# Two units at a time in the attention loop of a fused attention and feed-forward kernel

**Profile.** How to read it: one execution, slowest core, us unless ns; L and a number is a source line. 1 busy time by engine, 2 the same in 40 slices (tenths; PEclk the granted TensorE clock), 3 DMA queues, 4 the chain that set the end, 5 groups by cost and what they waited for, 6 DMA issues and landing times.

```text
span 179.4 us, 3850 instructions; the slowest of 8 cores (176.4 to 179.4 us)
## 1 busy us (share of the span) xinstructions
PE 166.9 (93%) x1389; PEld 139.1 (77%) x1389; DVE 134.7 (75%) x247; ACT 120.3 (67%) x245; POOL 89.3 (50%) x164
## 2 busy tenths in 40 slices
PE   7889799959999998999989999999999999999973
PEld 6566498849998996898867777788888888887763
DVE  0799875899279595899133789799899898868772
ACT  3435885425596799999391439899899888875210
POOL 3084681599999501514110976877867811000440
PEclk9999969987999999999999999999999999999999
DMA  4999900596063450060006300000000000000002
GB/s 91 337 251 331 334 24 0 177 250 274 0 239 84 164 221 0 4 234 0 4 0 234 117 0 5 1 1 6 2 5 3 7 5 1 5 3 4 0 32 84
DMA packets 4210, 15.85 MB, mean 88 GB/s; under 512 B 480, under 2 KB 1248, under 8 KB 2784
## 3 DMA queue, kind: packets, MB, share of 16 engines
q1 hardware_dynamic: 4192, 15.62, 26.8%
HBM read 15.02 MB, written 0.52 MB: 87 GB/s over the span
## 4 chain that ended last, share of the span: by engine, by line
PE 51%; DVE 15%; POOL 14%; ACT 13%; issue 3%; DMA 2%; SPq 0%; DVEq 0%; POOLq 0%; ACTq 0%
PE banks L393 17%; PE banks L595 9%; PE banks L619 8%; PE banks L634 8%; POOL kr L1149 4%; POOL rbuf L1141 4%; POOL kr L1146 3%; ACT w2h L720 3%; DVE stats L906 2%; DMA small_sb<-in_small 2%; PE banks L503 2%; POOL x L1220 2%; PE banks L449 2%; ACT kst L767 1%; PE banks L665 1%
## 5 line engine op out<-in xcount | busy, mean ns | idle before, releaser
L1048 DVE TENSOR_REDUCE nmx<-banks 128x1 f32<-128x512 f32 x64 | 40.8, 682 | 5.1 <-PE banks L595 5.1
L845 ACT ACTIVATE wt<-banks 128x512 f32<-128x512 f32 x64 | 34.8, 596 | 6.9 <-PE banks L619 6.2
L595 PE MATMUL banks<-kst,qst 128*128 128x512 f32 x64 | 27.7, 438 | 0.0
L619 PE MATMUL banks<-qst,kst 128*128 128x256 f32 x128 | 25.6, 289 | 0.5 <-ACT wt L845 0.5
L619 PEld LDWEIGHTS banks<-qst,kst 128*128 128x128 f32 x128 | 21.5, 188 | 3.7 <-ACT wt L845 1.2
L393 PE MATMUL banks<-x2h,w1h 128*128 128x256 f32 x64 | 19.0, 297 | 1.9 <-DVE x2l L928 1.9
L393 PE MATMUL banks<-x2h,w1l 128*128 128x256 f32 x64 | 18.6, 291 | 0.0
L393 PE MATMUL banks<-x2l,w1h 128*128 128x256 f32 x64 | 18.6, 291 | 0.0
L1116 POOL TENSOR_TENSOR rstd<-veps,small_sb 128x1 f32<-128x1 f32 x8 | 4.6, 584 | 27.4 <-DVE veps L914 27.4
L1155 POOL TENSOR_TENSOR kstg<-kr,kstg 128x256 fp32r<-128x256 f32 x8 | 8.1, 1022 | 18.7 <-ACT kstg L776 18.7
L634 PE MATMUL banks<-wt,va 128*17 128x128 f32 x512 | 17.1, 274 | 0.0
(11 more groups left out here) (178 smaller groups left out, 422.4 us busy)
## 6 DMA issues: line engine op xcount, KB each, us to landing
w1r<-in_w SPq DMA_DIRECT2D x4, 1024.0 KB, 13.3
w2r<-in_w SPq DMA_DIRECT2D x4, 1024.0 KB, 8.6
wkv<-in_wkv SPq DMA_DIRECT2D x2, 512.0 KB, 7.5
w1r<-in_l_wq SPq DMA_DIRECT2D x1, 1024.0 KB, 5.7
w2r<-in_l_wout SPq DMA_DIRECT2D x1, 1024.0 KB, 5.6
w2r<-in_l_wt SPq DMA_DIRECT2D x1, 1024.0 KB, 5.8
ct<-in_ctx SPq DMA_DIRECT2D x2, 256.0 KB, 4.5
x<-in_x SPq DMA_DIRECT2D x1, 512.0 KB, 6.6
```

What stands on the lines that cost most here:

```text
L595: pe.matmul(wait_bank(pe, "M", (u, n)), qst[:, u % RING, n // 2, n % 2, :], kst[:, 2 * q + n // 2, :], start=True, stop=True).then_inc(fil ...
L619: mm = pe.matmul(bank[b][:, pr * 2 * P:(pr + 1) * 2 * P], kst[:, 2 * q + pr, cols(n)], qst[:, u % RING, pr].rearrange("p h n -> p (h n)"), ...
L845: act.activation(wt[:, number % WT_RING, :], bank[SCORE_BANK[number]], ACT.Exp, scale=float(HD) ** -0.5).then_inc(exp_done, 1)
L1048: dve.tensor_reduce(nmx[:, u, n:n + 1], group(dve, "M", (u, n)), AX.X, ALU.max, negate=True).then_inc(emptied("M", (u, n)), 1)
```

**Starting point.**

| | before |
|---|---|
| timed, median of 3 runs | 181.97 us (180.46 to 187.67) |
| span of the profiled execution, slowest core | 179.4 us |
| spans of the 8 cores | 176.4 to 179.4 us |
| TensorE busy with matmuls | 166.9 us (93%) |
| VectorE busy | 134.7 us (75%) |
| ScalarE busy | 120.3 us (67%) |
| GpSimd busy | 89.3 us (50%) |
| granted TensorE clock, mean of the core | 0.980 |
| DMA, mean over the span | 88 GB/s |

**Task.**

```python
x = x + L0_xattn(layernorm(x), ctx)
x = x + L0_ffn(layernorm(x))
# third block
q = (layernorm(x) @ Wq).reshape(b, n, 32, 16)
k, v = jnp.split(ctx @ Wkv, 2, axis=-1)       # 512 context tokens, 32 heads
q, k = apply_axial_rope(q, pos), apply_axial_rope(k, pos)
logits = jnp.einsum('bqhd,bkhd->bhqk', q, k) / 4
attn = jnp.einsum('bhqk,bkhd->bqhd', jax.nn.softmax(logits, axis=-1), v)
x = x + attn.reshape(b, n, 512) @ Wout + bout
# fourth block: one product with ternary weights
w_t = jnp.clip(jnp.round(weight / (mean(abs(weight)) + eps)), -1, 1)
x = x + layernorm(x) @ (w_t * scale).T + bias
```

**Patch.** The maxima products of a unit go as two pairs, each pair into two neighbouring PSUM banks (4, 5 and 6, 7), and VectorE reduces both banks with one instruction. The maxima are made four units ahead. Rows of maxima, their copy and their DMAs, the query staging, the stack transposes and copies, and the output copy and normalisation are done once for a block of two units; the last two units have their outputs apart. The order of the loop, of its start and of its fills is rewritten; the value products move to bank 3, transposes "S" to bank 2, "T" to bank 4. What is computed is unchanged. Context and bookkeeping are cut from the diff.

```diff
@@ -50,9 +50,12 @@
 STAGE_RING = 4
 SCORE_BANKS = 2
 LAST_SCORE_BANKS = (0, 1, 5, 6)
-MAX_BANKS = 3
-LEAD = 3
-LAST_UNITS = UNITS - LEAD
+AV_BANK = 3
+BLOCKS = UNITS // 2
+MAX_BANKS = ((4, 5), (6, 7))
+LEAD = 4
+LAST_UNITS = UNITS - LEAD + 1
+OUTS = tuple((u, u + 1) for u in range(0, UNITS - 2, 2)) + ((UNITS - 2,), (UNITS - 1,))
 WARM_UP = 18
 
 
...
@@ -67,40 +70,38 @@
 def attention_step(u):
 
 
-    if u >= LAST_UNITS:
-        order = [("QK", u, 0), ("QK", u, 1), ("QK", u, 2), ("AV", u - 1, 0), ("QK", u, 3)] + FILL_MID.get(u, [])
-        return order + rows_and_output(u + LEAD - 1, u - 1) + FILL.get(u, [])
-    v = u + LEAD
-    order = [("M", v, 0), ("QK", u, 0), ("M", v, 1), ("QK", u, 1), ("AV", u - 1, 0), ("M", v, 2), ("QK", u, 2), ("M", v, 3), ("QK", u, 3)]
-    order += FILL_MID.get(u, [])
-    order += [("S", v + 2, 0)]
-    order = [e for e in order if e[0] in FILL_KINDS or 0 <= e[1] < UNITS]
-    return order + rows_and_output(v - 1, u - 1) + FILL.get(u, [])
+    v, block = u + LEAD, u // 2
+    late = [("RO", -1, len(OUTS) - 3)] if u == UNITS - 1 else []
+    rows = rows_and_output(block + 1, block - 2) if u % 2 == 0 else late
+    order = [("M", v, 0), ("QK", u, 0), ("QK", u, 1), ("AV", u - 1, 0)] + rows + [("M", v, 1), ("QK", u, 2), ("QK", u, 3)]
+    order += [("S", block + 3, 0)] if u % 2 else []
+    order = [e for e in order if e[0] == "RO" or 0 <= e[1] < (BLOCKS if e[0] == "S" else UNITS)]
+    return order + FILL.get(u, [])
 
 
 def rows_and_output(r, o):
 
-    return [("RO", r if r < UNITS else -1, o)] if r < UNITS or o >= 0 else []
-
-
-
-FILL_KINDS = ("T", "OP", "OA", "X4T", "X4R", "X3R", "FF", "QP", "LM", "LN", "TA", "TS", "TW", "LV", "AZ", "HOT")
-FILL_MID = {13: [("T", 1, 0), ("OP", 0, 0)], 14: [("OP", 0, 1), ("OP", 0, 2)], 15: [("T", 1, 1), ("OP", 0, 3)]}
-FILL = {11: [("TS", 0, 0)], 12: [("T", 0, 0)], 13: [("TW", 0, n) for n in range(KF)], 14: [("TW", 0, n) for n in range(KF, 2 * KF)], 15: [("OA", 0, 0), ("LM", 0, 0)]}
+    r, o = r if r < BLOCKS else -1, max(o, -1)
+    return [("RO", r, o)] if r >= 0 or o >= 0 else []
+
+
+
+FILL = {11: [("TS", 0, 0)], 12: [("T", 0, 0)] + [("TW", 0, n) for n in range(KF)], 13: [("OP", 0, 0), ("OP", 0, 1)] + [("TW", 0, n) for n in range(KF, 2 * KF)],
+        14: [("OP", 0, 2), ("OP", 0, 3)], 15: [("OA", 0, 0), ("LM", 0, 0), ("T", 1, 0)]}
 T_PARTS = ((0, 0, range(0, KF)), (1, 0, range(0, KF - 2)), (1, 1, range(KF - 2, KF - 1)), (1, 2, range(KF - 1, KF)))
 
-START = [("LV", 2, 1), ("S", 0, 0), ("HOT", 0, 4), ("M", 0, 0), ("S", 1, 0), ("M", 0, 1), ("LN", 2, 1), ("M", 0, 2), ("TA", 0, 0), ("HOT", 0, 4),
-         ("M", 0, 3), ("HOT", 0, 2), ("M", 1, 0), ("X3T", 1, 0), ("AZ", 0, 0), ("M", 1, 1), ("S", 2, 0), ("QP", 1, 0), ("RO", 0, -1), ("X3R", 1, 0)]
-START += [("M", 1, 2), ("QP", 1, 1), ("M", 1, 3), ("S", 3, 0), ("TA", 0, 1), ("M", 2, 0), ("QP", 1, 2), ("M", 2, 1), ("TA", 0, 2), ("RO", 1, -1),
-          ("M", 2, 2), ("S", 4, 0), ("M", 2, 3), ("HOT", 1, 4), ("TA", 0, 3)]
+START = [("LV", 2, 1), ("S", 0, 0), ("HOT", 0, 4), ("M", 0, 0), ("M", 0, 1), ("LN", 2, 1), ("TA", 0, 0), ("HOT", 0, 4), ("M", 1, 0), ("S", 1, 0),
+         ("X3T", 1, 0), ("AZ", 0, 0), ("M", 1, 1), ("X3R", 1, 0), ("QP", 1, 0), ("M", 2, 0), ("TA", 0, 1), ("QP", 1, 1)]
+START += [("RO", 0, -1), ("M", 2, 1), ("QP", 1, 2), ("S", 2, 0), ("M", 3, 0), ("TA", 0, 2), ("HOT", 1, 4), ("M", 3, 1), ("TA", 0, 3)]
 STEPS = [e for u in range(UNITS) for e in attention_step(u)]
-STEPS += [("AV", UNITS - 1, 1), ("AV", UNITS - 1, 2), ("OP", 1, 0), ("RO", -1, UNITS - 1), ("LN", 3, 0), ("OP", 1, 1), ("T", 1, 2),
-          ("OP", 1, 2), ("OP", 1, 3), ("X4T", 0, 0), ("OA", 1, 0), ("LM", 1, 0), ("X4R", 0, 0), ("LN", 3, 1), ("HOT", 2, 3),
+STEPS += [("AV", UNITS - 1, 1), ("RO", -1, len(OUTS) - 2), ("T", 1, 1), ("AV", UNITS - 1, 2), ("OP", 1, 0), ("OP", 1, 1), ("RO", -1, len(OUTS) - 1),
+          ("LN", 3, 0), ("OP", 1, 2), ("T", 1, 2), ("X4T", 0, 0), ("OP", 1, 3), ("OA", 1, 0), ("LM", 1, 0), ("X4R", 0, 0), ("LN", 3, 1), ("HOT", 2, 3),
           ("FF", 0, 0), ("FF", 0, 1), ("X4T", 1, 0), ("X4R", 1, 0), ("FF", 1, 0), ("FF", 1, 1)]
 ATTENTION = START + STEPS
 FIRST_ROWS = sum(kind == "RO" and o < 0 for kind, r, o in ATTENTION)
 ROWS_AT = {r: (r, o) for kind, r, o in ATTENTION if kind == "RO" and r >= 0}
 OUTPUT_AT = {o: (r, o) for kind, r, o in ATTENTION if kind == "RO" and o >= 0}
+OUT_OF = {u: o for o, units in enumerate(OUTS) for u in units}
 
 
 def psum_plan():
...
@@ -112,19 +113,17 @@
     order += [("AT", k, 2 + k) for k in range(CT)]
     order += [("XM", 0, 6), ("XM", 1, 7)]
     order += [("VP", 0, 0), ("VP", 1, 1), ("X2T", 0, 2), ("VP", 2, 3), ("X2T", 1, 4), ("KP", 2, 6), ("KP", 3, 7), ("VP", 3, 5)]
-    order += [("F1", p, p % 4) for p in range(PAIRS_F)]
-    order += [("F2", i, 5 - i) for i in range(T)]
+    order += [("F1", p, (0, 1, 2, 4)[p % 4]) for p in range(PAIRS_F)]
+    order += [("F2", i, (5, 3)[i]) for i in range(T)]
     order += [("KT", n, 6 + n % 2) for n in range(2 * QUADS)]
     order += [("X3T", 0, 0), ("QP", 0, 1)]
     for kind, u, n in ATTENTION:
-        if kind == "M":
-            order.append((kind, (u, n), 5 + (4 * u + n) % MAX_BANKS))
-        elif kind == "RO":
+        if kind == "RO":
             order.append((kind, (u, n), 2))
         elif kind in ("S", "TS"):
-            order.append((kind, u, 3))
+            order.append((kind, u, 2))
         elif kind == "T":
-            order.append((kind, (u, n), 3))
+            order.append((kind, (u, n), 4))
         elif kind == "OP" and n == 0:
             order.append((kind, u, (7, 5)[u]))
         elif kind == "X3T" or (kind == "QP" and n == 0):
...
@@ -370,14 +373,14 @@
             sp.dma_start(boutb[:], t["bout"]).then_inc(ld["bout"], 16)
             sp.dma_start(biasb[:], t["bias"]).then_inc(ld["bias"], 16)
 
-            for u in range(UNITS):
-                if ROWS_AT[u][1] >= 0:
-                    sp.wait_ge(rows_copied, u - FIRST_ROWS + 1)
+            for n in range(BLOCKS):
+                if ROWS_AT[n][1] >= 0:
+                    sp.wait_ge(rows_copied, n - FIRST_ROWS + 1)
                 else:
-                    wait_read(sp, "RO", ROWS_AT[u])
+                    wait_read(sp, "RO", ROWS_AT[n])
                 for h in range(2):
                     r = 64 * h + ROW_MAX
-                    sp.dma_start(f32(qst[r:r + 2, u % RING, :, h, :]), mrow[4 * h:4 * h + 4, u % 2]).then_inc(row_dma[u % 2], 16)
+                    sp.dma_start(f32(qst[r:r + 2, slots(n), :, h, :]), mrow[8 * h:8 * h + 8, n % 2]).then_inc(row_dma[n % 2], 16)
             for i in range(T):
                 for half in range(2):
                     c = slice(half * D // 2, (half + 1) * D // 2)
...
@@ -583,17 +586,25 @@
                 if kind == "S":
                     pe.wait_ge(qst_done, u + 1)
                     dst = wait_bank(pe, "S", u)
-                    for pr in range(2):
-                        tr = pe.transpose(dst[:, cols(pr)].bitcast(F32R), qstg[:, u % STAGE_RING, 2 * pr:2 * pr + 2, :].rearrange(
-                            "p h r -> p (h r)"), ident_r[:])
+                    for m in range(2):
+                        for pr in range(2):
+                            tr = pe.transpose(dst[:, cols(2 * m + pr)].bitcast(F32R), qstg[:, (2 * u + m) % STAGE_RING, 2 * pr:2 * pr + 2, :].rearrange(
+                                "p h r -> p (h r)"), ident_r[:])
                     tr.then_inc(filled("S", u), 1)
                 elif kind == "M":
                     if n == 0:
-                        wait_read(pe, "S", u)
+                        wait_read(pe, "S", u // 2)
                         wait_read(pe, "KT", 2 * q)
                         wait_read(pe, "KT", 2 * q + 1)
-                    pe.matmul(wait_bank(pe, "M", (u, n)), qst[:, u % RING, n // 2, n % 2, :], kst[:, 2 * q + n // 2, :],
-                              start=True, stop=True).then_inc(filled("M", (u, n)), 1)
+                    number, pair = 2 * u + n, MAX_BANKS[n]
+                    if u == 0:
+                        for b in pair:
+                            pe.wait_ge(free[b], BEFORE[b])
+                    else:
+                        pe.wait_ge(max_done, number - 1)
+                    for h, b in enumerate(pair):
+                        mm = pe.matmul(bank[b], qst[:, u % RING, n, h, :], kst[:, 2 * q + n, :], start=True, stop=True)
+                    mm.then_inc(max_ready, 1)
                 elif kind == "RO":
                     r, o = u, n
                     if r >= 0:
...
@@ -602,19 +613,22 @@
                         pe.wait_ge(ot_done, o + 1)
                     dst = wait_bank(pe, "RO", (r, o))
                     if r >= 0:
-                        tr = pe.transpose(dst[0:8, 0:P].bitcast(F32R), nms[:, r % 2, :], ident_r[:])
+                        tr = pe.transpose(dst[0:16, 0:P].bitcast(F32R), nms[:, r % 2, :], ident_r[:])
                     if o >= 0:
```

(145 more changed lines are left out.)

**Effect.** Slower: a run takes 12.7% more time than it did.

| | before | after |
|---|---|---|
| timed, median (4 runs each) | 181.93 us (180.46 to 187.67) | 204.22 us (203.67 to 205.18) |
| ratio to the time before | | 1.127, 95% interval 1.119 to 1.136 |
| profiled execution: span of its slowest core | 179.4 us | 202.4 us (timed 204.24 us) |
| TensorE / VectorE / ScalarE busy | 166.9 / 134.7 / 120.3 us | 178.0 / 128.0 / 118.4 us |
| instructions | 3850 | 3633 |

In some executions part of the cores run slower whatever the kernel is, and the ratios here leave these out: without them the kernel before took 180.46 to 181.97 us, and 179.87 to 181.86 us beside the experiments.

What follows compares the result with a forecast made beforehand. The prediction took TensorE to bound the steady loop at 3.38 us a unit. Its terms, +1.8, +0.8, -0.8, -0.8 and -0.3 us, summed to +0.7 us on 181.97: 182.6 us, range 179.3 to 185.6.

Steps and rivals of the forecast that it cites:

- every second time the stack transposes: Loop, between score pairs: two maxima products, 0.48 us, plus these transposes, against about 1.15 us for two exponentials.
- Waits for exponentials: Loop: the second product of the next score pair waits about 0.3 us every other unit, +1.8 us.
- The start: Before the first score product: VectorE reduces maxima for 9.6 us instead of 7.8 us, partly hidden, counted +0.8 us.
- One unit with maxima fewer in the loop: Loop: one unit with maxima moves out, but with only two score banks gains little, -0.8 us.
- The tail: End: ternary weights come earlier on VectorE, so the residual addition no longer waits behind them, -0.8 us.
- Two reductions of 1.22 us per unit: Loop, VectorE, off the path: four reductions of 682 ns become two of about 1.2 us, an estimate.
- The small saving in row transposes: Loop, TensorE: one small row transpose dropped in two units, under 0.1 us; row savings counted -0.3 us.

**Why the prediction was wrong.**

The forecast was 182.6 us, within 179.3 to 185.6 us, as a change that moves little. The kernel took 204.22 us. Of the 23.0 us between the two profiled spans 8.8 us are waits for the stack of queries, 6.1 us a lower TensorE clock behind these waits, 2.8 us the rest of ten units in the loop, 3.1 us lie before the loop's first value products ("unit 0") and 2.2 us behind those of unit 10. A unit is 128 queries by 4 heads.

**The main cause was not in the forecast.** The new order transposes a block's stacked queries at the end of an odd unit, and the next instructions of TensorE are the maxima products that read this stack. Between the two stand ScalarE's exponentials of the scores just made and two stack copies of 0.6 us each. TensorE stood idle 1.7 us, five times. Ten units took 45.52 us with these waits at full clock and 36.72 us with the stack ready in time, so the waits cost 8.8 us in all. With the transposes alone moved one unit earlier the kernel took 190.29 us, and two units 7.2 to 7.4 us instead of 9.1 to 10.7 us. Where in the kernel before each stack was transposed directly ahead of its products, and nothing else was changed, it took 197.01 us. So the main cause is the distance between transposing and reading, not the sharing of work by two units.

**The step that failed:** the forecast said that between one pair of scores and the next "lie two maxima products, 0.48 us, and every second time the stack transposes". It counted the transposes as TensorE time, half a microsecond that even helps to hide an exponential. It did not ask what the products behind them read. The diff says it: at the end of step u = 2 x block + 1 it issues stack block + 3, that is units u + 5 and u + 6, and the next step begins with the maxima of unit (u + 1) + 4 = u + 5. The kernel before had a whole step between the two.

**The clock was not in the forecast either.** It cost 6.1 us of the 23.0 us between the spans. With seven products whose results nobody reads put into each of the five waits and nothing else changed, the granted clock stayed 1.00 in the loop, ten units took 45.52 us instead of 51.59 us, and the time fell to 198.72 us.

**Waits for exponentials:** the forecast said that score products issued in pairs on two banks would wait about 0.3 us for ScalarE in every other unit, +1.8 us in all. The mechanism is there and the size was too small: a pair of score products took 0.97 us instead of 0.47 us once in two units, 0.5 us. With the stack in time, ten units were still 36.72 - 33.92 = 2.8 us slower than before. When the score products were also spread again, ten units took 35.61 us, 1.1 us less, so pairing them is only a part by the traces. The times of the two kernels, 190.29 and 188.98 us, are too close to tell them apart.

**The start** was forecast at +0.8 us, for more maxima that VectorE reduces ahead of the first score product. From the first stack transposes to the value products of unit 0 it took 117.91 - 100.15 = 17.76 us instead of 114.81 - 99.49 = 15.32 us, so +2.4 us. In the chain TensorE waits there for the maxima of unit 3 (a reduction of 1.23 us, then the split on GpSimd) before it can transpose their row, which the new order wants ahead of further products. It stands idle 0.72 us for this; what makes up the other 1.7 us stays open. Another 0.7 us had arisen ahead of the first stack transposes, whose start lies between 96.5 and 100.2 us on the cores of the two kernels. The direction was right and the term three times too small. The forecast had also set 0.65 us for a one-bank reduction, where the page has 0.682 us on average; that shifts the term by 0.4 us, away from what was measured.

**One unit with maxima fewer in the loop** was forecast at -0.8 us. It gave nothing: from the value products of unit 10 to those of unit 14 it took 183.55 - 169.43 = 14.1 us, and 162.60 - 148.66 = 13.9 us before.

**The tail** was forecast at -0.8 us, because the ternary weights come earlier on VectorE and the residual addition no longer waits behind them. This much came true: the addition began 1.9 us behind the start of unit 14's value products instead of 3.0 us. But behind it the tail became longer, and from those value products to the end it took 2.0 us more than before. The residual addition now stands in VectorE's order between the outputs of units 12 and 13, for which VectorE waits, and transposed outputs, for which TensorE waits:

```profile
185.03 0.21 DVE L1105 RECIPROCAL rinv<-banks 128x8 f32<-128x8 f32 x1 [1.93 <-PE banks L619]
185.27 0.29 DVE L1108 TENSOR_TENSOR atok<-banks,rinv 128x128 f32<-128x128 f32 x1
185.48 0.68 DVE L1117 TENSOR_TENSOR x<-banks,x 128x512 f32<-128x512 f32 x1
...
187.21 0.41 DVE L1114 TENSOR_TENSOR atl<-banks,ath 128x256 fp32r<-128x256 f32 x1
```

VectorE idles 1.93 us for the output transposes, then adds the residual and takes its moments, and only at 187.21 us works on the transposed outputs whose bank the next transposes of TensorE need; TensorE stands idle 0.65 us for this. This is read from the trace. No run changes it.

**What held:** the loop of the kernel before was bound by TensorE, with slack on VectorE and ScalarE. Two reductions of 1.22 us per unit, forecast at 1.2 us, were off the path, and the work saved there bought nothing: in the changed kernel with the stack in time VectorE was busy 5.4 and TensorE 7.3 of 7.4 us. The small saving in row transposes was too small to be seen.

**What to carry to other kernels.**

When an order is rewritten by hand, list for each product what it reads and how many instructions stand between the writer and the reader; where a copy on another engine lies between the two, a producer moved next to its consumer becomes a wait, and the wait includes whatever the copying engine has queued ahead. A shared step doubles the lump that has to fit into that distance, so the lead has to be counted in finished copies, not in units issued. And where TensorE must wait in a loop, look at the granted clock behind the wait: here a wait of 1.7 us cost another 1.5 us when the clock fell after it.

**What the runs showed of the hardware.**

The granted clock fell after idle stretches of 1.7 us. The changed kernel in windows of 2 us (length, TensorE busy, granted clock, DMA share, GB/s):

```profile
140.00:142.00 2.00, 0.30 (x1) 1.00 0.00 0
142.00:144.00 2.00, 2.00 (x27) 0.65 0.00 0
144.00:146.00 2.00, 2.00 (x23) 0.50 0.00 0
146.00:148.00 2.00, 2.00 (x11) 0.99 0.01 4
```

TensorE idles until 141.7 us, and then, busy again, runs at 0.50, the lower of its two levels (1.2 of 2.4 GHz). A unit's value products took 1.84 us there instead of 1.00 us. Each fall cost about 10.63 - 9.13 = 1.5 us, nearly as much as the wait ahead of it. On this core, the slowest, it followed four of the five waits, not the one at 130.9 to 132.6 us. The other cores ran the same order with the same waits, and there the clock fell after two, three or four of them, 25 falls in 40 waits on the eight cores; the core with the shortest span, 197.3 us, had two. So the same wait does not always bring the clock down. With the seven products in each wait, and with the stack transposed one unit earlier, the clock fell on no core in the loop. In the kernel before with each stack transposed directly ahead of its products TensorE idled about 1.1 us in every 4.69 us, and the clock stayed at 1.00 through the whole loop on every core. The Trainium skill, "TensorE: Matmul & The Clock Gate", section "A second HAM failure mode: psum-queue depth-cycling", tells of a kernel whose short idle times between groups of products are frequent enough to send the clock back and forth between its two rates. The windows above agree, with 0.50 and 1.00; the waits of 1.1 us, though more frequent, did not do it.

Work that is thrown away can pay: 35 products put into the five waits shortened the kernel from 204.22 to 198.72 us. Better is to have no wait: with the stack transposed one unit earlier the kernel took 190.29 us.

The stack copies started late because they stood behind exponentials in ScalarE's order: in the wait at 130.9 us the transposes ended before 131.0 us and the first copy began at 131.33 us, as the second of two exponentials begun at 130.36 us ended. The Trainium skill, "PSUM — Partial Sum Buffer", section "Engine vs sequencer instructions", states that ScalarE's queue is strictly first in, first out. The trace agrees: no copy overtook an exponential.
